# The loads of a four-slot ring move from SyncE to ScalarE, and bc_w is asked for early in the last step

## The edit

ScalarE issues every ring load, in between its own work: the first four once x2 is there, the others ahead of and behind the two GELUs of a step. SyncE issues the residents 0 to 26, all of gate_w, the residents 27 to 49, and then the eight parts of bc_w, each as soon as its slot's piece has been used in the last step. The waits for used pieces stay the same.

```diff
-            for r in range(RING_BEHIND):
-                load_resident(r)
-            for turn in range(RING):
-                load_through_ring(turn)
-            for r in range(RING_BEHIND, R_B):
-                load_resident(r)
+            for r in range(R_B):
+                load_resident(r)
+            sp.wait_ge(x2_ready, 2)
             for k in range(KD):
                 sp.dma_start(gate_slot[k], gate_w[:, k]).then_inc(gate_in[k], 16)
-                if k % 2:
-                    load_through_ring(RING + k // 2)
-            r = R_B
-            for turn in range(RING + KD // 2, STREAMED):
-                while r < RES and resident[r] < through_ring[turn][1]:
-                    load_resident(r)
-                    r += 1
-                load_through_ring(turn)
-            for r in range(r, RES):
+            for r in range(R_B, RES):
                 load_resident(r)
...
-            last_begins = ring_turn(LAST, streamed[0])
-            for turn in range(STREAMED, len(through_ring)):
-                load_through_ring(turn)
-                for _ in range(LATER_BEHIND.get(turn - last_begins, 0)):
-                    load_later()
-            while later:
-                load_later()
+            for k in range(KD):
+                sp.wait_ge(used, used_to(LAST, resident[k]))
+                sp.dma_start(bc_slot[k], bc_w[:, k]).then_inc(bc_in[k], 16)
...
+            act.wait_ge(x2_ready, 2)
+            for turn in range(RING):
+                act.dma_start(slots(RES + turn), ffn_w[through_ring[turn][1]]).then_inc(ring_in[turn], 16)
             for n in range(2):
                 act.wait_ge(zT_full, n + 1)
                 copy(zT[:, 4 * n:4 * n + 4, :], shaped(bank(GATE + n), k=4, t=P)).then_inc(zT_ready, 1)

+            def load_through_ring(turn):
+                if turn >= RING:
+                    act.wait_ge(used, used_to(*through_ring[turn - RING]))
+                act.dma_start(slots(RES + turn % RING), ffn_w[through_ring[turn][1]]).then_inc(ring_in[turn % RING], 16)
+
+            def reload(step, first, end):
+
+                for h in streamed:
+                    turn = ring_turn(step, h) + RING
+                    if first <= h < end and turn < len(through_ring):
+                        load_through_ring(turn)
+
             for step in range(STEPS):
+                heard = 0
                 for i in range(CHUNKS):
+                    reload(step, heard, (i + 1) * PER + i)
+                    heard = (i + 1) * PER + i
                     act.wait_ge(hsum_ready, CHUNKS * step + i + 1)
                     nc.scalar.activation(hidT[i], hidT[i], ACT.Gelu).then_inc(hidT_ready, 1)
+                if step < LAST:
+                    reload(step, heard, HALVES)

             act.wait_ge(used, used_to(LAST, END_H - 1))
             nc.scalar.activation(gt, ps[:, GATE * BANK:(GATE + 2) * BANK], ACT.Tanh, scale=0.5).then_inc(gt_ready, 1)
             copy(x2_copy, ps[:, X2 * BANK:(X2 + 2) * BANK]).then_inc(x2_copied, 1)
+            reload(LAST, heard, HALVES)
```

More of the change, by code:

```diff
@@ L223, in build @@
         agg_in = [sem(f"agg_in{q}") for q in range(4)]
-        RING_BEHIND = R_WO + 5
         GATE_FROM, GATE_EVERY = 14, 2
         IN_FLIGHT = 16
-        LATER_BEHIND = {4: 1, 5: 1, 8: 1, 12: 1}
         res_in = [sem(f"res_in{r}") for r in range(IN_FLIGHT)]
@@ L318, in load_resident @@
                 sp.dma_start(slots(r), ffn_w[resident[r]]).then_inc(res_in[r % IN_FLIGHT], 16)
[L320 to L325, removed]
-            for r in range(RING_BEHIND):
+            for r in range(R_B):
                 load_resident(r)
-            for turn in range(RING):
-                load_through_ring(turn)
-            for r in range(RING_BEHIND, R_B):
+            sp.wait_ge(x2_ready, 2)
+            for k in range(KD):
+                sp.dma_start(gate_slot[k], gate_w[:, k]).then_inc(gate_in[k], 16)
+            for r in range(R_B, RES):
                 load_resident(r)
             for k in range(KD):
-                sp.dma_start(gate_slot[k], gate_w[:, k]).then_inc(gate_in[k], 16)
-                if k % 2:
-                    load_through_ring(RING + k // 2)
-            r = R_B
-            for turn in range(RING + KD // 2, STREAMED):
-                while r < RES and resident[r] < through_ring[turn][1]:
-                    load_resident(r)
-                    r += 1
-                load_through_ring(turn)
-            for r in range(r, RES):
-                load_resident(r)
-            later = list(range(KD))
-            def load_later():
-                k = later.pop(0)
                 sp.wait_ge(used, used_to(LAST, resident[k]))
                 sp.dma_start(bc_slot[k], bc_w[:, k]).then_inc(bc_in[k], 16)
-            last_begins = ring_turn(LAST, streamed[0])
-            for turn in range(STREAMED, len(through_ring)):
-                load_through_ring(turn)
-                for _ in range(LATER_BEHIND.get(turn - last_begins, 0)):
-                    load_later()
-            while later:
-                load_later()
             sp.wait_ge(bc_row_zero, 1)
```

## The program it belongs to

```
x = x + xattn(layernorm(x), ctx_512)       # cross attention
x = x + attn(layernorm(x))                 # linear recurrence over 32 positions
y = layernorm(x)
thought = layer_norm(y)[:, -1, :] @ agg_w + agg_b  # one row for each batch entry
for _ in range(4):                                 # K_STEPS
    t = layer_norm(thought)
    t = gelu(t @ d1_w + d1_b)                      # 1024 -> 4096
    thought = thought + (t @ d2_w + d2_b)          # 4096 -> 1024
broadcast = (thought @ bc_w + bc_b)[:, None, :]
gate = sigmoid(y @ gate_w + gate_b)
x = x + layer_norm(y + gate * broadcast)
```

## Baseline

| | us |
|---|---|
| time, median of 3 runs | 286.15 (285.27 to 288.37) |
| profiled execution, its own time | 283.95 |
| span of its slowest core | 282.1 |
| TensorE busy in the span | 238.7 (85%) |
| ScalarE busy | 18.4 (7%) |
| span's cores, least to most | 276.0 to 282.1 |

### One profiled run, no edit

The page is one execution under the profiler, slowest core; times in us unless marked ns, Lnnn a source line. Parts: engine busy times, 40 slices in busy tenths (PEclk is TensorE's granted clock), DMA queues, the critical chain, the costliest instruction groups (busy, mean ns, idle before and its releaser), DMA issues.

```text
span 282.1 us, 5460 instructions; the slowest of 8 cores (276.0 to 282.1 us)
## 1 busy us (share of the span) xinstructions
PE 238.7 (85%) x2440; PEld 110.2 (39%) x2440; DVE 70.8 (25%) x230; ACT 18.4 (7%) x35; POOL 22.6 (8%) x40
## 2 busy tenths in 40 slices
PE   7699875998873967999995966899999999989980
PEld 2599833443730421232331322323552345215630
DVE  2237064005266431010010000431043104301145
ACT  1024030000300100000000000000000000002001
POOL 7000003000600101000000000010001000120000
PEclk9688896689999575999988999799999999999995
DMA  5999999999999996999999999768877787999911
GB/s 143 334 315 330 340 328 347 336 343 345 333 304 335 323 342 173 306 318 340 339 336 346 326 312 339 250 210 286 287 231 243 274 292 236 258 325 358 354 69 74
DMA packets 20982, 82.36 MB, mean 292 GB/s; under 512 B 2744, under 2 KB 2888, under 8 KB 18912
## 3 DMA queue, kind: packets, MB, share of 16 engines
q1 hardware_dynamic: 20668, 82.02, 88.2%
q10 hardware_dynamic: 292, 0.01, 0.1%
HBM read 81.50 MB, written 0.52 MB: 291 GB/s over the span
## 4 chain that ended last, share of the span: by engine, by line
PE 57%; DMA 18%; issue 10%; DVE 9%; SPq 2%; POOL 2%; DVEq 0%; POOLq 0%; ACT 0%
PE ps L963 18%; DMA mem<-in_ffn_w_dram 15%; PE ps L944 11%; PE ps L857 7%; PE ps L809 6%; PE ps L927 5%; DMA mem<-in_WkT_dram 3%; PE ps L799 2%; PE ps L902 2%; SPq L318 2%; PE ps L871 1%; PE ps L880 1%; PE ps L828 1%; POOL mem L407 1%; PE ps L776 1%
## 5 line engine op out<-in xcount | busy, mean ns | idle before, releaser
L944 PE MATMUL ps<-mem 128*4 128x256 f32 (+1 forms) x1216 | 63.0, 356 | 9.4 <-DMA mem<-in_ffn_w_dram 9.2
L963 PE MATMUL ps<-mem 128*4 128x512 f32 (+1 forms) x512 | 61.8, 610 | 4.4 <-DVE mem L683 2.9
L944 PEld LDWEIGHTS ps<-mem 128*4 128x4 f32 x1216 | 31.4, 88 | 41.3 <-DMA mem<-in_ffn_w_dram 17.3
L963 PEld LDWEIGHTS ps<-mem 128*4 128x4 f32 (+1 forms) x512 | 12.7, 89 | 46.9 <-issue 43.3
L785 PE MATMUL ps<-mem 128*128 128x256 f32 (+1 forms) x54 | 24.8, 573 | 2.4 <-POOL mem L383 1.6
L407 POOL TENSOR_TENSOR mem<-mem 128x1 f32<-128x1 f32 (+1 forms) x10 | 7.8, 785 | 221.5 <-DVE mem L658 149.4
L673 DVE STREAM_TRANSPOSE mem<-ps 128x512 f32<-128x512 f32 x8 | 5.7, 717 | 55.9 <-PE ps L963 55.9
L857 PE MATMUL ps<-mem 128*128 128x512 f32 x32 | 18.5, 752 | 0.8 <-DVE mem L608 0.8
L725 DVE SCALAR_TENSOR_TENSOR mem<-ps,mem 128x128 f32<-128x128 f32 x4 | 1.4, 338 | 69.9 <-PE ps L944 69.9
L809 PE MATMUL ps<-mem 128*128 128x128 f32 x128 | 16.5, 299 | 0.0
L809 PEld LDWEIGHTS ps<-mem 128*128 128x128 f32 x128 | 16.4, 215 | 0.0
(11 more groups left out here) (146 smaller groups left out, 135.2 us busy)
## 6 DMA issues: line engine op xcount, KB each, us to landing
mem<-in_ffn_w_dram SPq DMA_DIRECT2D x106, 512.0 KB, 13.4
mem<-in_WqT_dram SPq DMA_DIRECT2D x4, 1024.0 KB, 15.5
mem<-in_WoT_dram SPq DMA_DIRECT2D x4, 1024.0 KB, 26.7
mem<-in_agg_w_dram SPq DMA_DIRECT2D x4, 1024.0 KB, 19.8
mem<-in_gate_w_dram SPq DMA_DIRECT2D x8, 512.0 KB, 10.9
mem<-in_bc_w_dram SPq DMA_DIRECT2D x8, 512.0 KB, 8.5
mem<-in_WkT_dram SPq DMA_DIRECT2D x1, 1024.0 KB, 9.2
mem<-in_WvT_dram SPq DMA_DIRECT2D x1, 1024.0 KB, 21.2
```

What stands on the lines that cost most here:

```text
L944: last = nc.tensor.matmul(out[32 * n:32 * n + NB, :], hidT[i][:, at, :], piece_of(step, h)[:, n * W4 + cols.start:n * W4 + cols.stop], sta ...
L963: last = nc.tensor.matmul(hid_bank(step, i)[32 * j:32 * j + through, :], tT[:, k, 0:through], piece_of(step, h)[:, j % 2 * H4:(j % 2 + 1) ...
```

## Forecast, written ahead of the run

DMA engines were taken to bound step 0, and TensorE the later steps except where ring pieces land late. About +1 us in step 0 and +3 to +4 in the last step gave +4 on 286.15: 290.0 us, range 285.0 to 294.5.

## On the chip

Slower: a run takes 4.0% more time than it did.

The kernel after takes 295.03 us (294.21 to 295.92), the kernel before 284.6 us (both are medians of six runs): ratio 1.0399, 95% interval 1.0351 to 1.0447. It is 4.0% slower. Runs in which the cores of one die showed a lower clock than the others are left out of all ratios here, so a ratio need not be that of the two medians.

The account below looks back on a forecast made before the run.

Parts of the forecast that it names:

- The filled hole: Step 0: gate_w and the residents behind it fill a stretch where the DMA engines run dry, gaining 3.5 us.
- Three ring loads of step 1 ahead of step 0's last residents: End of step 0: three loads, issued early in their own queue, share the engines with the last residents, costing 4.6 us.
- a net of 1: Step 0: the gain from the idle DMA stretch and the loss to three early ring loads come to about +1 us.
- Steps 1 and 2: Middle steps: no change, as each ring piece has 2.0 us, more than a load's 1.55 us at full rate.
- The last step: Eight early bc_w loads take equal shares, so ring loads take 3.1 us against 2.0 needed: +3 to +4 us.
- four slots: Last step: the ring's slack, taken off the 1.1 us that each of some eight loads falls behind.
- bc_w landing earlier: After the last step's ring loads: all of bc_w landing earlier gives nothing back.
- The way to the other side: Ring loads too thin to delay residents, bc_w fits, hole filled: 283 us or a little less; faster by over 1%: 0.13.

## Looking back

### Why the prediction was wrong

Predicted were 290.0 us (285.0 to 294.5), slower; measured 295.03. The direction was right, and so were the two places where time was to be lost: step 0's last residents and the last step. The sum was too small, in two terms.

- **Main cause: loads that are not yet needed got a queue of their own and shared the DMA engines with loads that were.** With the three first ring loads of step 1 put back behind the residents and bc_w back behind the ring loads, ScalarE still the issuer, the kernel took 283.68 us where the kernel before took 282.82 and the changed one 295.02 on the same chip. That ScalarE issues late is not the cause: in the changed kernel each ring load from the fifth on went out 0.02 us after the use it waits for.
- **The filled hole, forecast as a gain of 3.5 us in step 0: the step that failed first.** The hole (171 GB/s for 7 us, because the issuing engine waited for the first used piece) was filled, to 326 GB/s. But it was read on one core, the slowest of one execution; the other seven moved 274 to 375 GB/s in the same stretch, and in a second profile no core had the hole. The issuing engine paused on every core, but the loads it had already issued kept the DMA engines busy. The kernel with ring and bc_w in one queue and the three loads put back has no such pause either, and on the chip of that second profile its last resident landed no earlier than before (173.9 against 173.4 us): where no hole was, there was nothing to gain. The time is that of the slowest core, whichever it is, and filling a hole that one core has in one run can shorten that core alone.
- **Three ring loads of step 1 ahead of step 0's last residents, forecast at 4.6 us: right.** The last resident landed 4.5 us later in the median of the cores (173.3 to 177.9). With the three loads alone put back behind the residents, it landed at 176.3 us, against 180.8 with them ahead on the same chip; with bc_w put back too, within 0.5 us of before. With no gain from the hole to set against it, step 0 ended 5.4 us later where a net of 1 was forecast. The other 0.9 us of the 5.4 lie behind the landing and go with TensorE's clock: on the cores granted 0.85 to 1.00 there the rest of the step took 6.1 us, on the three granted 0.54 to 0.60 it took 7.8 to 8.7. On the second chip the end of step 0 moved by 4.6 us and the landing by 4.7. Only against the core with the hole was the net small: from it to the slowest core after, step 0's end moved by 1.9 us.
- **Steps 1 and 2, forecast unchanged: right,** 56.7 us for the two before and 56.8 after.
- **The last step, forecast at +3 to +4 us: the mechanism was right, the size wrong.** It grew by 6.2 us; with bc_w alone asked for later it was 35.0 us, against 40.0 with bc_w early on the same chip. Equal shares held: ring piece and bc_w part landed in pairs, mostly within 1 us of each other, on one core every 3.1 us. What was mis-sized was the slack taken off, "four slots": eight loads that each fall 1.1 us behind are 8.8 us, so some 5 us were taken off. From the use that frees a slot to the use of its new piece there are about 18 pieces, 18 x 28.4 / 64 = 8.0 us, and before the change a load of this step already took 7.1 to 8.3 us of it (each core's median of the ten); there was next to no slack. After, it took 10.7 to 11.7 us, so by estimate each pass through the four slots lost about 3 us, and the step's ten loads make two and a half passes, 7 to 8 us. TensorE's waits for ring pieces were 7.4 us in the median of the cores, 1.7 before.
- **bc_w landing earlier, forecast to give nothing back: right.** From the spread to the end it was 9.9 us before and after.

The way to the other side that the forecast named, about 283 us, needed the ring and bc_w to fit beside each other; the waits show that they did not.

### What to carry to other kernels

One queue in the order of need is a priority list; moving loads to a second queue drops it: here one load of each queue landed every 3.1 us, though only the one was waited for. So a load that nobody waits for yet belongs behind the urgent ones in their queue, or, failing that, is asked for later (with bc_w late but in its own queue, 0.6% of the 4.0% was left); which engine issues it mattered 0.3% at most. Before an idle stretch of the DMA engines is booked as a gain, it is worth reading the same stretch on the other cores and in a second profile; and the slack of a ring is the time from freeing a slot to its next use, less the time that a load takes now.

### What was not expected of the hardware

A load's 16 parts landed much further apart once a second queue was busy: for the residents from piece 35 on, the first and the last part were 3.1 us apart in the median of the cores before, and 7.0 us after, while the parts of step 0's ring loads from piece 37 on, in the other queue, were 1.6 us apart. So a resident could be nearly all there and still hold TensorE. It was not the cause of the loss: in the kernel with ring and bc_w in one queue on ScalarE, and the residents on SyncE, the residents' parts were still 5.5 us apart (on that chip 4.4 before and 6.2 with the change) and the time came back. Why the parts of one queue drift so was not tried.
